# A mixture-of-experts output sum split over two DRAM tensors, joined by one accumulating transfer

### Which function is being tuned?

```python
weights, sel = jax.lax.top_k(probs, TOP_K)            # 8 experts, top 2
token_idx = jnp.repeat(jnp.arange(N), TOP_K)
ys = jax.vmap(mlp)(w1, w2)                            # gelu(toks @ w1e) @ w2e
res = ys[expert_flat, jnp.arange(cap)] * gate[:, None]
out = jnp.zeros((N, D)).at[token_idx].add(res)        # two rows are added to each token
h = h + out
```

### Which lines change?

A second tensor in DRAM, `odd_sum`, has the shape of the output and is set to zero early by a DRAM to DRAM copy out of a tensor of zeros. (Its spare rows get what the source has there, and they are not read.) Blocks with an even number are added to `out`, blocks with an odd number to `odd_sum`. Each of the two has a semaphore of its own, and a scatter waits for the last one to the same target. The waits on the buffers of `y` and `held_rows` count on these two semaphores. When both are complete, one accumulating DMA from GpSimd adds the 592 token rows of `odd_sum` to `out`, and the program ends when it has landed.

```diff
+            sp.dma_start(odd_sum[:, :], empty_w[0:OUT_ROWS, 0:D]).then_inc(sum_cleared, 16)
...
                 if b - HELD >= FIRST:
-                    sp.wait_ge(out_stored, 16 * (b - HELD + 1))
+                    sp.wait_ge(stored[b % 2], 16 * ((b - HELD) // 2 + 1))
...
-            sp.wait_ge(out_stored, 16 * NB)
+            sp.wait_ge(merged, 16)
...
+            pool.wait_ge(out_started, 16 * T)
+            pool.wait_ge(sum_cleared, 16)
             for b in range(NB):
                 pool.wait_ge(y_ready, b + 1)
-                if b == 0:
-                    pool.wait_ge(out_started, 16 * T)
-                else:
-
-                    pool.wait_ge(out_stored, 16 * b)
+
+                if b >= 2:
+                    pool.wait_ge(stored[b % 2], 16 * (b // 2))
...
-                nc.gpsimd.indirect_dma_start(out=out[:, :], out_offset=bass.IndirectOffsetOnAxis(ap=where, axis=0),
-                                             in_=y[:, b % 4, :], in_offset=None, compute_op=ALU.add).then_inc(out_stored, 16)
+                nc.gpsimd.indirect_dma_start(out=(out, odd_sum)[b % 2][:, :], out_offset=bass.IndirectOffsetOnAxis(ap=where, axis=0),
+                                             in_=y[:, b % 4, :], in_offset=None, compute_op=ALU.add).then_inc(stored[b % 2], 16)
+            pool.wait_ge(stored[0], 16 * -(-NB // 2))
+            pool.wait_ge(stored[1], 16 * (NB // 2))
+            nc.gpsimd.dma_start(out[0:TOK, :], odd_sum[0:TOK, :], accum_op=ALU.add, max_dma_last_dim=4 * D).then_inc(merged, 16)
...
                 if b >= 4:
-                    dve.wait_ge(out_stored, 16 * (b - 3))
+                    dve.wait_ge(stored[b % 2], 16 * ((b - 4) // 2 + 1))
```

More of the change, by code:

```diff
@@ L90, with vit_tower @@
 C_END = C_TOK + T
-def vit_tower(nc, xT, embed_w, pos_w, ident_w, att_a, att_b, att_r, route_w, prefix_w, expert_w, empty_w, slots, out):
+def vit_tower(nc, xT, embed_w, pos_w, ident_w, att_a, att_b, att_r, route_w, prefix_w, expert_w, empty_w, slots, odd_sum, out):
     ctx = ExitStack()
@@ L249, in vit_tower @@
         holds_zero = sem("holds_zero")
-        out_stored = sem("out_stored")
+        stored = [sem("stored_even"), sem("stored_odd")]
+        sum_cleared = sem("sum_cleared")
+        merged = sem("merged")
         pool_const = sem("pool_const")
@@ L1407 @@
     args.append(nc.dram_tensor("slots", (128 * NB, P_END), F32).ap())
+    args.append(nc.dram_tensor("odd_sum", (OUT_ROWS, D), F32).ap())
     args.append(nc.dram_tensor("out", (OUT_ROWS, D), F32, kind="ExternalOutput").ap())
```

### What did one profiled run look like?

One profiled execution on the slowest core, in us unless ns is written; L12 is line 12 of the kernel. 1 busy time (PEld: TensorE's weight loads), 2 busy tenths in 40 slices (PEclk: granted clock), 3 DMA queues, 4 the chain that ended last, 5 costly groups with the idle time before them and its releaser, 6 DMA issues.

```text
span 182.4 us, 3514 instructions
## 1 busy us (share of the span) xinstructions
PE 153.3 (84%) x1206; PEld 143.9 (79%) x1206; DVE 115.1 (63%) x310; ACT 98.6 (54%) x204; POOL 72.5 (40%) x74
## 2 busy tenths in 40 slices
PE   7699999999999998589898699999999999970000
PEld 7578787999999987589898699999999999970000
DVE  1047687875657895898599999768866666430000
ACT  2051388987721256881769859777555555530000
POOL 8113137800001352147759745553333333442342
PEclk9999999999999999999999999999999999999555
DMA  6999940000000089999917021212233232222222
GB/s 178 270 374 393 468 195 0 0 5 2 0 4 4 0 257 385 375 374 374 307 57 165 21 25 22 21 24 23 44 48 46 44 50 22 22 22 25 22 22 22
DMA packets 15459, 21.48 MB, mean 118 GB/s; under 512 B 1754, under 2 KB 13098, under 8 KB 15410
## 3 DMA queue, kind: packets, MB, share of 16 engines
q1 hardware_dynamic: 12546, 18.62, 30.4%
q0 software_dynamic: 2896, 2.62, 10.3%
HBM read 18.16 MB, written 4.83 MB: 126 GB/s over the span
## 4 chain that ended last, share of the span: by engine, by line
PE 36%; DMA 28%; DVE 18%; issue 7%; ACT 5%; SPq 2%; POOLq 1%; POOL 1%; DVEq 0%
DMA out<-y,held_rows 24%; PE featP L960 5%; PE turnP L746 4%; DMA x_sb<-xT 4%; PE featP L793 4%; PE tokP L681 3%; PE featP L852 3%; PE featP L772 3%; PE tokP L984 3%; PE featP L907 2%; DVE ew L1110 1%; DVE hl L1297 1%; DVE ew L1107 1%; ACT ew L514 1%; PE tokP L986 1%
## 5 line engine op out<-in xcount | busy, mean ns | idle before, releaser
L960 PE MATMUL featP<-ew,xs 128*128 (+1 forms) x170 | 34.0, 345 | 1.7 <-ACT xs L621 1.7
L461 POOL DMA_INDIRECT out<-y,held_rows x13 | 20.3, 1558 | 37.0 <-DMA out<-y,held_rows 34.3
L984 PE MATMUL tokP<-ew,hh 128*128 (+1 forms) x102 | 30.4, 360 | 2.2 <-DVE hl L1297 2.0
L960 PEld LDWEIGHTS featP<-ew,xs 128*128 128x128 f32 x170 | 29.0, 188 | 2.1 <-issue 1.9
L392 POOL TENSOR_TENSOR rstd<-ve,mhalf 128x1 f32<-128x1 f32 x15 | 9.4, 623 | 43.6 <-DVE ve L1027 43.6
L986 PE MATMUL tokP<-ew,hl 128*128 (+1 forms) x102 | 25.6, 251 | 0.0
L597 ACT ACTIVATE act_full<-featP 128x768 f32<-128x768 f32 x17 | 13.8, 813 | 16.1 <-PE featP L960 16.1
L984 PEld LDWEIGHTS tokP<-ew,hh 128*128 128x128 f32 x102 | 19.1, 188 | 3.8 <-issue 3.8
L986 PEld LDWEIGHTS tokP<-ew,hl 128*128 128x128 f32 x102 | 19.4, 191 | 0.0
L1297 DVE TENSOR_TENSOR hl<-turnP,hh 128x384 fp32r<-128x384 f32 x34 | 17.3, 551 | 1.5 <-ACT hh L605 1.5
L1304 DVE SCALAR_TENSOR_TENSOR y<-tokP,slot_gate,y_low 128x192 f32<-128x192 f32 x13 | 5.4, 418 | 18.6 <-ACT y_low L614 18.4
(11 more groups left out here) (198 smaller groups left out, 349.7 us busy)
## 6 DMA issues: line engine op xcount, KB each, us to landing
w_raw<-expert_w SPq DMA_DIRECT2D x8, 768.0 KB, 11.5
w_raw<-expert_w SPq DMA_DIRECT2D x8, 576.0 KB, 11.3
slots<-empty_w SPq DMA_DIRECT2D x1, 1708.5 KB, 15.3
x_sb<-xT SPq DMA_DIRECT2D x4, 384.0 KB, 7.2
held_rows<-slots SPq DMA_DIRECT2D x13, 100.5 KB, 2.1
embed_sb<-embed_w SPq DMA_DIRECT2D x2, 288.0 KB, 3.7
wa<-att_a SPq DMA_DIRECT2D x1, 418.0 KB, 7.0
x_sb<-xT SPq DMA_DIRECT2D x2, 192.0 KB, 3.9
```

The source lines that it names most:

```text
L461: nc.gpsimd.indirect_dma_start(out=out[:, :], out_offset=bass.IndirectOffsetOnAxis(ap=where, axis=0), in_=y[:, b % 4, :], in_offset=None, ...
L960: mm = pe.matmul(featP[:, 1, half, 0:F // 2], xs[:, q % 2, g, c], up_cols(b, part + F // 2 * half), start=(k == 0), stop=(k == len(terms) ...
L984: pe.matmul(tokP[:, b % 2, 0:2 * D], hh[:, c], down_cols(b, j, 2), start=(j == 0), stop=(j == FC - 1), skip_group_check=True)
```

### What were the times without the change?

| what | value |
|---|---|
| median of 3 runs | 185.49 us (185.09 to 186.2) |
| profiled execution: its own time | 184.19 us |
| profiled execution: its span | 182.4 us |
| busy: PE / DVE / ACT / POOL | 153.3 / 115.1 / 98.6 / 72.5 us |
| stretch 145 to 165 us: PE busy | 18.45 of 20 us |
| stretch 165 to 182 us: PE busy | 0 of 17 us |
| share of the chain that ended last: DMA `out<-y,held_rows` | 24% |
| scatters from `held_rows`: count, landing after issue | 13, median 3.5 us |
| idle time of GpSimd ahead of them, ended by the scatter before | 34.3 us |

### Did it help?

The edit saved 2.5% of the run time.

| kernel | runs | median | ratio to before, 95% interval |
|---|---|---|---|
| before | 5 | 185.09 us | |
| changed | 5 | 179.0 us (178.39 to 183.32) | 0.9748 (0.9701 to 0.9794) |
| changed, timed again with the experiments | 4 | 178.35 us (before there: 183.96 us) | 0.9717 (0.9647 to 0.9787) |

The change makes the kernel faster. The medians differ by 6.1 us in the first comparison and by 5.6 us in the second; the ratio of the first, on 185.09 us, gives 4.7 us (3.8 to 5.5 us). The ratios leave out runs that took over 1.5% more than the fastest of their kernel at a lower granted clock; the medians count every run. The quotient of the medians is 0.967 in the first comparison, outside the interval of its ratio, and 0.969 in the second, inside its own. So the gain is given here as 4.7 to 6.1 us, and no closer.

The account below looks back on a forecast made before the run. The GpSimd scatter train was taken to bound the end: 11.3 us come off, a merge of 0.7 + 7.6 us goes on, landing 3.0 us earlier. Forecast 182.5 us, range 180.3 to 186.3 us.

Parts of the forecast that it names:

- The end is set by the train and not by the matmuls: End of kernel: 17 accumulating scatters on GpSimd set it; the last block, combined at 164.95 us, is scattered at 177.45 us.
- The train runs at the pace of the blocks and never makes up its starting lag: Scatters on GpSimd: 4.2 us each, against combines every 3.6 to 4.3 us, so the lag from the start stays.
- Two trains together take a block every 2.3 us: Scatters to two targets: 1.56 us of descriptor work and 0.71 us between, well under the combines' pace, so the lag goes.
- The gain before the merge, forecast at 11.3 us: Last scatter: starts at about 166.1 us, lands at 169.6 us instead of 180.9 us, taking 11.3 us off the path.
- The merge, forecast at 0.7 + 7.6 us: Added at the end: 0.7 us ahead, then 4.1 us for 455 KB, 1.6 us descriptor work, some 1.9 us fixed latency.
- Clearing the second sum costs nothing: Early in the kernel: 553 KB moved while the DMA queues are idle after the first loads, at no cost.
- The way to the slower side, a merge of 14 us at half the rate or on few engines: Merge at the end: accumulating at half rate or on few DMA engines, 14 us, about 189 us total; chance of slower 0.15.

### Why was the prediction right in its mechanism and too small in its gain?

**Main cause.** Before, each block's accumulating scatter waited for the one before it to land, and the last one stood in line for 12.08 us behind its combine (165.37 to 177.45 us). With two targets it stands there for 0.28 us. The merge at the end takes 5.8 us of that back. A kernel with all its blocks in one train but with the clearing and the merge took 190.02 us, against 178.35 us for the changed kernel beside it and 183.96 us for the kernel before: the second target takes off 11.7 us and the merge puts on 6.1 us. The changed kernel gained 5.6 us there, and 6.1 us by the medians of the first comparison.

**The end is set by the train and not by the matmuls: right.** The last combine ends at 165.00 us in the changed kernel and at 165.37 us before, and yet the span fell from 182.4 to 176.2 us.

**The train runs at the pace of the blocks and never makes up its starting lag: right.** With two trains for the first eight blocks and one for the rest, the lag was 0.28 us at block 8 and again at block 12, and 1.08 us at the last; that kernel took 180.4 us, or 179.74 us without the one run of 182.78 us, which had a lower granted clock. Most of the lag is made at block 0, whose scatter goes out 9.05 us after its combine: GpSimd is at a cast of weights for 5.3 us of that, waits 1.0 us for the gates and multiplies the block by them in 2.5 us. It stays because one scatter costs 4.2 to 4.3 us and the combines are mostly 4.3 us apart. The last two combines come faster (4.1 and 3.6 us), and that and two slow landings, after which the next scatter went out 5.1 and 5.5 us after the one before, add most of the other 3 us.

**Two trains together take a block every 2.3 us: right for a scatter alone, too quick for the first blocks.** While the lag is made up the trace has gaps of 1.90 and 2.26 us between scatters. But ahead of them stand gaps of 2.83, 4.04 and 4.74 us, because GpSimd first multiplies blocks 1 to 3 by their gates, in up to 3.40 us. The forecast left this work out. It did no harm, as the lag was gone by block 6 of 17.

**The gain before the merge, forecast at 11.3 us: right.** The last scatter was to be issued 0.7 us after its combine; it was 0.28 us. Its landing took 3.74 us and not 3.5. From the combine on the landing of the last scatter comes 11.5 us sooner, and the combine itself ends 0.4 us sooner.

**The merge, forecast at 0.7 + 7.6 us: too large by 2.5 us. This is the step that failed.** It was issued 0.02 us after the last landing and landed in 5.8 us. Both halves of the term were too large. A merge of 144 rows (108 KB) landed in 3.3 us and one of 592 (444 KB) in 5.8 us; if the time grows evenly with the bytes, 3.3 us of the 5.8 are bytes and 2.5 us are fixed. The fixed part was 3.5 us in the forecast (1.6 us of descriptor work and 1.9 us of latency): descriptor work for 592 rows in order took 1.21 us, less than the 1.56 us of a scatter of 128 rows with an index each.

The bytes were put at 4.1 us. Their rate came from the clearing of `slots`, a copy of zeros from DRAM to DRAM, 1708.5 KB in 15.3 us from issue to landing, and those 15.3 us hold more than bytes. They hold a fixed part, which the forecast then added a second time. Without its own 1.9 us of latency the same row gives 127.5 KB a microsecond and 3.5 us for 444 KB, an estimate. (The forecast also set 455 KB of 1000 bytes against KB of 1024, which makes 0.1 us.) And the clearing was issued at 12.4 us of the span, behind the loads of expert weights, into DMA engines that were already full. The windows of the kernel before show it (busy time of the engines, clock, DMA share, GB/s):

```profile
10.00:12.00 2.00, 1.63 (x9) 1.11 (x7) 1.08 (x2) 1.95 (x4) 0.00 (x0) 1.00 1.03 394
12.00:14.00 2.00, 1.93 (x12) 1.92 (x12) 1.13 (x6) 0.65 (x2) 0.57 (x1) 1.00 1.04 397
...
18.00:20.00 2.00, 2.00 (x14) 1.77 (x12) 1.63 (x6) 0.64 (x3) 0.02 (x1) 1.00 1.02 391
20.00:22.00 2.00, 1.77 (x11) 1.09 (x11) 0.97 (x4) 1.00 (x5) 0.53 (x1) 1.00 1.72 636
```

How much of the 15.3 us was a place in line is not shown; no run clears `slots` alone. The forecast also took the accumulation to be free, which it isn't: as a plain copy the same rows landed in 4.2 us, 1.6 us sooner. So the two errors had opposite signs: 4.1 us too much for a copy (8.3 against 4.2 us), 1.6 us too little for the adding. That they made up for each other in part is luck.

The Trainium skill, "DMA: Bandwidth & Descriptors", section "Anatomy of one DMA — SWDGE (gpsimd) path", puts one DMA issued from GpSimd at about 2.0 us fixed and its bytes at 436 KB (of 1000 bytes) a microsecond; an estimate by it for 455 KB is 3.0 us. The plain copy from DRAM to DRAM took 4.2 us and the adding one 5.8 us, so the traces do not agree, and the measurement decides.

**Clearing the second sum costs nothing: right within 0.3 us, but not for the reason given.** The forecast had it run while the DMA queues were idle after the first loads. It was issued at 15.3 us of the span, behind the clearing of `slots`, and landed 12.8 us later. The window around its issue in the changed kernel has the DMA engines full (share 0.99, 397 GB/s):

```profile
14.00:16.00 2.00, 2.00 (x13) 1.77 (x14) 1.52 (x4) 0.64 (x3) 1.26 (x1) 1.00 0.99 397
```

It cost nothing because nobody waited for it: the kernel with all blocks in one train, the clearing and the merge was above the kernel before by 6.1 us, of which 5.8 us are the merge.

**The way to the slower side, a merge of 14 us at half the rate or on few engines: did not come.** The merge landed in 5.8 us, at up to 183 GB/s.

**The size.** A gain of 3.0 us was forecast, for 182.5 us. Measured were 179.0 us, below the range of 180.3 to 186.3 us; the gain is 6.1 us by the medians and 4.7 us (3.8 to 5.5 us) by the ratio. By the traces the gain from the last combine on is 5.8 us; 2.5 of the 2.8 us between that and the forecast are the merge, 0.3 us the rest.

Why the scatters had to be in a train at all is in the Trainium skill, "DMA: Bandwidth & Descriptors", section "Rules for kernel authors": an accumulate reads its destination and writes it later, so another write to the same bytes in between is lost unless the earlier semaphore is waited for. No run here shows a lost addition.

### What carries over to other kernels?

Before a chain of dependent transfers is split to the end, compare its pace with that of its producer: if the two are about equal, the queue seen at the end was made at the start, and a second target for the first blocks alone removes nearly all of it (the last scatter went out 1.08 us after its combine, against 0.28 us with two targets throughout and 12.08 us with one). A second sum pays only when its merge is shorter than the place in line that it removes. Take the price of a transfer that will run alone from a row that ran alone, and don't add a fixed part to a rate that has it in it already: the landing time of the clearing held its own latency and stood in a stretch where the DMA engines were full.

### What did the runs show of the hardware that was not expected?

- An accumulating transfer from DRAM to DRAM of 444 KB took 5.8 us and the same as a plain copy 4.2 us, at nearly the same peak rate (183 and 199 GB/s) but the packets' time was a share of 1.2 to 1.3 of the engines against 0.4 to 0.6. Of the 1.6 us, 1.1 us lie ahead of the first 80 to 90 KB.
- Without the merge, the program did not end with its last scatter: in the one trace of it SyncE waited for TensorE's sequencer for 2.5 us at the close, against 1.2 us in the kernel before, so 1.3 us of the saving were not seen. Why is open.
- GpSimd's multiplication of a block of 128 x 192 by its gates took 0.76 to 3.42 us in these kernels, and the longest ones stand in kernels with two trains. It changed nothing at the end; its cause is open.
